# Joining the token stages of a two-layer transformer block and entering the next batch's tokens inside the last stage

**Trace summary.** The page is one execution under the profiler, slowest core; times in us unless marked ns, Lnnn a source line. Parts: engine busy times, 40 slices in busy tenths (PEclk is TensorE's granted clock), DMA queues, the critical chain, the costliest instruction groups (busy, mean ns, idle before and its releaser), DMA issues. The chain is left out here.

```text
span 3573.5 us, 54823 instructions
## 1 busy us (share of the span) xinstructions
PE 3126.1 (87%) x18400; PEld 2511.1 (70%) x18400; DVE 2182.5 (61%) x5525; ACT 1630.5 (46%) x2586; POOL 68.5 (2%) x122
## 2 busy tenths in 40 slices
PE   4999999977997999869849999999779979998698
PEld 4999999966775444448649999999667754444486
DVE  5667777765664677362556777777556637773635
ACT  3555555542222476533235555555422224666332
POOL 0000000000000100000000000000000000000000
PEclk9999999989998699989969999999899986999899
DMA  1000000011421000022110000000114110000121
GB/s 51 19 18 18 18 18 18 10 59 44 106 61 36 1 1 1 16 68 70 53 51 19 18 18 18 18 18 10 59 44 111 56 36 1 1 1 25 60 70 53
DMA packets 119011, 122.43 MB, mean 34 GB/s; under 512 B 24640, under 2 KB 82752, under 8 KB 118848
## 3 DMA queue, kind: packets, MB, share of 16 engines
q1 hardware_dynamic: 118848, 120.39, 11.4%
HBM read 103.59 MB, written 16.78 MB: 34 GB/s over the span
## 5 line engine op out<-in xcount | busy, mean ns | idle before, releaser
L549 PE MATMUL heads_fill<-heads_w,xT_hi 128*128 128x384 f32 x2048 | 531.3, 340 | 12.9 <-DVE heads_w L743 12.9
L586 PEld LDWEIGHTS heads_agg_ps<-heads_vn,heads_attn 128*128 128x128 f32 x4096 | 490.8, 192 | 25.2 <-DVE heads_attn L785 3.8
L586 PE MATMUL heads_agg_ps<-heads_vn,heads_attn 128*128 128x128 f32 x4096 | 493.3, 275 | 4.5 <-ACT heads_agg L677 2.4
L1029 PE MATMUL gu_gu<-xT_hi,gu_w 128*128 128x512 f32 x1408 | 449.4, 401 | 42.0 <-DVE gu_w L1083 42.0
L785 DVE TENSOR_TENSOR heads_attn<-heads_aff 128x1024 f32<-128x1024 f32 x256 | 313.3, 1224 | 252.0 <-PE heads_agg_ps L586 149.4
L1367 ACT ACTIVATE heads_ex<-heads_p 128x512 f32<-128x512 f32 (+3 forms) x768 | 335.6, 494 | 157.0 <-PE heads_p L1302 153.5
L549 PEld LDWEIGHTS heads_fill<-heads_w,xT_hi 128*128 128x128 f32 x2048 | 368.5, 190 | 16.3 <-DVE heads_w L743 13.7
L1029 PEld LDWEIGHTS gu_gu<-xT_hi,gu_w 128*128 128x128 f32 x1408 | 268.3, 191 | 108.7 <-issue 43.6
L549 PE MATMUL heads_fill<-heads_w,xT_lo 128*128 128x384 f32 x1024 | 344.3, 336 | 0.0
L664 ACT ACTIVATE heads_aff<-heads_sim,heads_hc 128x1024 f32<-128x1024 f32 x256 | 285.1, 1114 | 127.8 <-PE heads_sim L575 122.1
L637 ACT ACTIVATE heads_qkvg<-heads_fill 128x384 f32<-128x384 f32 x256 | 125.4, 490 | 419.7 <-PE heads_fill L549 419.7
(11 more groups left out here) (205 smaller groups left out, 4429.1 us busy)
## 6 DMA issues: line engine op xcount, KB each, us to landing
w_raw<-in_Wkv SPq DMA_DIRECT2D x32, 384.0 KB, 4.3
gu_raw_gu<-in_gu_words SPq DMA_DIRECT2D x22, 512.0 KB, 4.6
out_wraw<-in_Wo SPq DMA_DIRECT2D x40, 256.0 KB, 3.1
w_raw<-in_Wqg SPq DMA_DIRECT2D x32, 256.0 KB, 3.7
mid<-out_new SPq DMA_DIRECT2D x32, 256.0 KB, 2.0
down_x<-mid SPq DMA_DIRECT2D x32, 256.0 KB, 2.7
gu_sc_gu<-in_gu_scales SPq DMA_DIRECT2D x22, 256.0 KB, 4.4
gu_raw_down<-in_down_words SPq DMA_DIRECT2D x22, 256.0 KB, 3.3
```

The costliest lines, as they stand in the source:

```text
L549: mm = pe.matmul(out, xT[x][:, k, j * P:(j + 1) * P], w[y][:, k, :], start=(k == 0 and (x, y) == PAIRS[0]), stop=(k == KD - 1 and (x, y) = ...
L586: mm = pe.matmul(agg_ps[:, t, :], attn[j % 2][:, t * P:(t + 1) * P], vn[e][:, j, :], start=(j == 0 and t % HALF == 0), stop=(j == NT - 1), ...
L1029: mm = pe.matmul(gu_ps[c][a][:], w[e][y][:, k, a, :], xT[x][:, k, c * 512:(c + 1) * 512], start=(k == 0 and (x, y) == PAIRS[0]), stop=(k = ...
```

**Starting point.**

| what | value |
|---|---|
| time, median of 3 | 3574.89 us (3573.58 to 3576.36) |
| profiled execution: its time / its span | 3575.14 us / 3573.5 us |
| instructions | 54823 |
| TensorE matmul | 3126.1 us, 87% of the span |
| VectorE | 2182.5 us, 61% |
| ScalarE | 1630.5 us, 46% |
| mean granted TensorE clock | 0.928 |
| TensorE in gate/up, waits for weights (L1029 <- L1083) | 42.0 us in 4 waits |
| TensorE in the stage in, waits for hat (L274 <- L326) | 67.4 us in 16 waits |
| TensorE in out, waits for hat (L274 <- L326) | 55.6 us in 20 waits |
| TensorE in down, waits for hat (L274 <- L326) | 16.3 us in 4 waits |
| TensorE in qkv, waits for weights (L1151 <- L882) | 18.3 us in 3 waits |

**Reference program.**

```python
x = x + _layernorm(_L0_attn_ref(_layernorm(x), Wqg, Wkv, Wo, ls_iaw, ls_hws))          # 16 heads
x = x + _layernorm(_L0_ffn_ref(_layernorm(x), gate_up_packed, ..., down_scales))      # fp4 weights, 1408 wide, rms norm at its end
x = x + _layernorm(_L1_attn_ref(_layernorm(x), Wq, Wk, Wv, Wo))                       # 32 query heads in 8 groups, causal
x = x + _layernorm(_L1_ffn_ref(_layernorm(x), gate_w, up_w, down_w, gate_s, up_s, down_s))
# a feed-forward layer: h = silu(x @ gate.T) * (x @ up.T); y = h @ down.T
```

**Modification.** Gate/up 0, down 0 and qkv become one stage, and so do out 1, gate/up 1 and down 1, with one barrier at the end of each. Stages keep their barrier between heads and out, after out 0, and around the heads. `finish_tokens` now returns one program for each engine instead of a block, and calls an `extra` after each tile: in down 0 it loads and splits the qkv weights and runs the qkv projection of the first tiles before the last transposes; in out 1 it splits the first two gate/up weights and runs the first two gate/up items; in down 1 of the first batch it enters the tokens of the second. Entering tokens takes the moments of four tiles at a time and holds six tiles, in the first entry too. The first two gate/up tiles are taken in the order (0,0), (1,0), (0,1), (1,1) (tile, half of the tokens). Several buffers move: tiles of successive stages share memory by fixed addresses, the fp4 scales have one buffer instead of eleven, and the qkv weights two raw buffers instead of four. All loops over batches, tiles and gate/up steps are unrolled; only the loops inside heads 0 are kept. The functions `gate_up` and `layer1_qkv` become classes with nearly the same instructions per tile. The core of the diff, new lines:

```diff
+class EnterTokens:
...
+    def load(self, sp, t):
+        if t >= self.SLOTS:
+            sp.wait_ge(self.s_tr, t - self.SLOTS + 1)
+        sp.dma_start(self.x[t % self.SLOTS][:], self.x_in(t)).then_inc(self.s_load[t], 16)
...
+    def moments(self, dve, half):
+        link = Chain(dve, self.s_dve)
+        link.body(self.links)
+        tiles = range(half * NT // 2, (half + 1) * NT // 2)
+        cols = slice(half * NT // 2, (half + 1) * NT // 2)
+        for t in tiles:
+            dve.wait_ge(self.s_load[t], 16)
+            link.mark(dve.bn_stats(self.stats[:, t, :], self.x[t % self.SLOTS][:]))
+        link.settle()
+        dve.memset(self.spare[:], 0.0)
+        for t in tiles:
+            link.mark(dve.bn_aggr(self.mv[:, t, :], self.stats[:, t, :]))
+        link.settle()
+        rstd, var, tmp = self.rstd[:, cols], self.var[:, cols], self.tmp[:, cols]
+        link(dve.tensor_scalar(var, self.mv[:, cols, 1], LN_EPS, None, ALU.add))
+        rsqrt(link, dve, rstd, var, tmp)
+        dve.scalar_tensor_tensor(out=self.shift[:, cols], in0=self.mv[:, cols, 0], scalar=-1.0, in1=rstd,
+                                 op0=ALU.mult, op1=ALU.mult).then_inc(self.s_stat, 1)
+        self.links += link.count
...
+    def hat(self, act, t):
+        act.wait_ge(self.s_stat, 2 * t // NT + 1)
+        x = self.x[t % self.SLOTS]
+        act.activation(x[:], x[:], ACT.Identity, bias=self.shift[:, t:t + 1], scale=self.rstd[:, t:t + 1]).then_inc(self.s_hat, 1)
...
+        for t in range(NT):
+            products(t)
+            if more and t >= 2:
+                transposes(t - 2)
+            extra.tensor(pe, t)
+        if more:
+            transposes(NT - 2)
+        extra.tensor(pe, NT)
+        if more:
+            transposes(NT - 1)
+        extra.tensor(pe, NT + 1)
...
+class GateUp:
...
+    ITEMS = [(0, 0), (1, 0), (0, 1), (1, 1)] + [(i, c) for i in range(2, KI) for c in range(2)]
...
+    def item(self, pe, n, halves=(0, 1)):
+        i, c = self.ITEMS[n]
+        if halves[0] == 0:
+            pe.wait_ge(self.s_log, i + 1)
+            if n >= 2:
+                pe.wait_ge(self.s_h, n - 1)
+            if self.x_ready and n in (0, 2):
+                self.x_ready(pe, c)
+        for a in halves:
+            for k in range(KD):
+                for x, y in PAIRS:
+                    mm = pe.matmul(self.gu_ps[n % 2][a][:], self.w[i % 2][y][:, k, a, :], self.xT[x][:, k, c * 512:(c + 1) * 512],
+                                   start=(k == 0 and (x, y) == PAIRS[0]), stop=(k == KD - 1 and (x, y) == PAIRS[-1]))
+            mm.then_inc(self.s_mm, 1)
...
+            self.lo_down(dve, i)
+            if i == KI - 1 and last:
+                last(dve)
+            self.product(dve, 2 * i + 1)
...
+    def h_ready(self, eng, t, c):
+        eng.wait_ge(self.s_h, self.ITEMS.index((KI - 1, 0 if t < NT // 2 else 1)) + 1)
...
+class QkvProjection(Extra):
...
+    def tensor(self, pe, t):
+        if t == NT - 1:
+            self.project(pe, 0)
+        if t == NT:
+            self.project(pe, 1)
+        if t == NT + 1:
+            for i in range(2, NT):
+                self.project(pe, i)
+    def scalar(self, act, t):
+        if 1 <= t <= KD:
+            self.weights.split_hi_one(act, t - 1)
+        if t == NT:
+            self.read_q(act, 0)
+        if t == NT + 1:
+            for i in range(1, NT):
+                self.read_q(act, i)
+    def vector(self, dve, t):
+        if 1 <= t <= KD:
+            self.weights.split_lo_one(dve, t - 1)
+        if t == NT:
+            self.read_kv(dve, 0)
+        if t == NT + 1:
+            for i in range(1, NT):
+                self.read_kv(dve, i)
...
+class GateUpAhead(Extra):
...
+    def tensor(self, pe, t):
+        if t == NT - 1:
+            self.gu.item(pe, 0)
+        if t == NT:
+            self.gu.item(pe, 1, (0,))
+        if t == NT + 1:
+            self.gu.item(pe, 1, (1,))
+    def scalar(self, act, t):
+        if t == 1:
+            self.gu.hi_gu(act, 0)
+        if t == 4:
+            self.gu.hi_gu(act, 1)
+        if t == NT - 1:
+            self.gu.silu(act, 0)
+    def vector(self, dve, t):
+        if t == 1:
+            self.gu.lo_gu(dve, 0)
+        if t == 4:
+            self.gu.lo_gu(dve, 1)
+        if t == NT:
+            self.gu.product(dve, 0)
...
+class EnterAhead(Extra):
...
+    def sync(self, sp, t):
+        if t == -1:
+            for i in range(EnterTokens.SLOTS):
+                self.e.load(sp, i)
+        if t == 1:
+            self.e.fetch(sp)
+        if t == 4:
+            for i in range(EnterTokens.SLOTS, NT):
+                self.e.load(sp, i)
+    def tensor(self, pe, t):
+        for i in {2: (0, 1), 3: (2, 3), 6: (4, 5), 7: (6, 7)}.get(t, ()):
+            self.e.transposes(pe, i)
+    def scalar(self, act, t):
+        for i in {2: (0, 1), 3: (2, 3), 6: (4, 5), 7: (6, 7)}.get(t, ()):
+            self.e.xt_hi(act, i)
+        for i in {1: (0, 1), 2: (2, 3), 5: (4, 5), 6: (6, 7)}.get(t, ()):
+            self.e.hat(act, i)
+    def vector(self, dve, t):
+        for i in {2: (0, 1), 3: (2, 3), 6: (4, 5), 7: (6, 7)}.get(t, ()):
+            self.e.xt_lo(dve, i)
+        if t == 0:
+            self.e.moments(dve, 0)
+        if t == 5:
+            self.e.moments(dve, 1)
...
+        for b in range(B):
+            tag = "ab"[b]
+            first_head = head_weights(K["w_raw"], T["Wqg"], T["Wkv"], 0)
+            if b == 0:
+                with Stage(nc, "ina") as st:
+                    enter_first(nc, st, K, tile_of(x0, 0), first_head)
...
+            with Stage(nc, "ffn0" + tag) as st:
...
+                    @block.tensor
+                    def _(pe):
+                        gu.tensor(pe)
+                        down.tensor(pe)
...
+                    @block.scalar
+                    def _(act):
+                        gu.scalar(act, last=down.first_scalar)
+                        down.scalar(act)
...
+                    @block.sync
+                    def _(sp):
+                        weights.load(sp)
+                        out1.sync(sp)
+                        sp.dma_start(ds[:], T["down_s"].unsqueeze(0).to_broadcast([P, D])).then_inc(s_ds, 16)
+                        gu.sync(sp, begun=2)
+                        out1.stored(sp)
+                        down.sync(sp)
+                        down.stored(sp)
+                        if enter:
+                            enter.fetched(sp)
+                    @block.tensor
+                    def _(pe):
+                        out1.tensor(pe)
+                        gu.tensor(pe, begun=2)
+                        down.tensor(pe)
+                    @block.scalar
+                    def _(act):
+                        out1.first_scalar(act)
+                        out1.scalar(act)
+                        gu.scalar(act, begun=1, last=down.first_scalar)
+                        down.scalar(act)
+                    @block.vector
+                    def _(dve):
+                        out1.first_vector(dve)
+                        out1.vector(dve)
+                        gu.vector(dve, begun=1, last=down.first_vector)
+                        down.vector(dve)
...
```

More of the change, by code:

```diff
@@ new lines, in enter_first @@
+def enter_first(nc, st, K, x_in, prefetch):
+    e = EnterTokens(st, st, [st.ps(f"tr{i}") for i in range(2)], K, x_in, prefetch)
+    with nc.Block() as block:
+        @block.sync
+        def _(sp):
+            for t in range(4):
+                e.load(sp, t)
+            e.fetch(sp)
+            for t in range(4, NT):
+                e.load(sp, t)
+            e.fetched(sp)
+        @block.tensor
+        def _(pe):
+            for t in range(NT):
+                e.transposes(pe, t)
+        @block.scalar
+        def _(act):
+            e.hat(act, 0)
+            e.hat(act, 1)
+            for t in range(NT):
+                e.xt_hi(act, t)
+                if t + 2 < NT:
+                    e.hat(act, t + 2)
+        @block.vector
+        def _(dve):
+            e.moments(dve, 0)
+            e.xt_lo(dve, 0)
+            e.xt_lo(dve, 1)
+            e.moments(dve, 1)
+            for t in range(2, NT):
+                e.xt_lo(dve, t)
@@ L189, in finish_tokens @@
+Finish = namedtuple("Finish", "sync stored tensor first_scalar scalar first_vector vector s_xt_lo")
+def finish_tokens(st, mem, K, x_in, x_out, *, kc, src, w, y_ps, tr_ps=None, norm="layer", y_scale=None, more=True,
+                  weights=None, w_ready=None, src_ready=None, transpose=None, x_mem=None, hat_mem=None, extra=Extra()):
     ident, xT = K["ident"], K["xT"]
-    product = kc > 0
     chunks = ((0, (kc + 1) // 2), ((kc + 1) // 2, kc))
-    if product:
-        lhs = [[st.sb(f"lhs{c}{part}", [P, chunks[c][1] - chunks[c][0], P], F32R) for part in range(2)] for c in range(2)]
-        y_ps = [st.ps(f"y{i}") for i in range(2)]
@@ L195, in finish_tokens @@
[L195 to L200, removed]
```

(135 more changed lines are left out.)

887 lines of the change are left out of this document (412 added, 475 removed).

**Estimate beforehand.** TensorE was taken to bound the kernel, busy 3126 us, 87% of the span. Savings of 2*17 + 2*14 + 20 + 28 + 8 = 118 us, less 11 us for VectorE, gave 3468 us, range 3435 to 3505.

**Outcome.** New time over old: 0.9649, so faster.

The changed kernel takes 3451.89 us (median of 4 runs, 3451.27 to 3454.32) against 3575.62 us for the kernel before, measured beside it: a ratio of 0.9649, 95% interval 0.9628 to 0.9670, or 124 us less.

The account below looks back on a forecast made before the run.

Parts of the forecast that it names:

- down 0 into qkv, both batches: Join of down 0 and qkv: 16.7 us idle, about 3 us left idle; 17 us saved per batch.
- out 1 into gate/up 1, both batches: Join of out 1 and gate/up 1: 18.8 us idle, filled by gate/up items; 14 us saved per batch.
- gate/up into down, four joins: Starting operand splits before the last product removes nearly all idle time: 5 us each, 20 us in four joins.
- down 1 of batch 1 into the heads of batch 2: Between batches: 52 us gap becomes 15 us, transposes lengthen down by 9 us; saves 28 us, once.
- first entry by fours: First entry of tokens, taken four tiles at a time: another 8 us saved.
- given back by VectorE: VectorE's added work in down 0, out 1 and down 1 costs time: 11 us taken off the saving.
- The waits at the joins: TensorE's idle time at stage joins gets filled, leaving about 3 us at down 0 and 3.5 us at out 1.
- The clock: Down 0 into qkv: granted clock of 0.64 to 0.67 stretches the work by some 4 us.
- Slower by VectorE's delays: Rival: added VectorE work delays down and out tiles, 20 us in six stages, about 3590 us; slower by over 0.2%, chance 0.04.

Follow-up runs that it names:

- run 512: Not a follow-up run: in the sentence "Against it run 512 columns", run is a verb, and 512 columns run against a matmul's stationary tile.

**Why the prediction was right.**

Forecast were 3468 us and a saving of 107 us; measured were 3451.9 us and 124 us. The main cause is the one that was forecast: at the joins, where one stage ends and the next begins, TensorE now has work from the neighbouring stage. With all joins closed again by barriers and everything else kept, the kernel took 3554.0 us, 102 us more. By the traces 87 us of that lie outside heads 1, the attention heads of the second layer, whose code is the same in all these kernels and whose time varies by 10 us and more. So the overlap is worth 87 to 102 us of the 124. Outside heads 1, 31 us of the gain stayed with the joins closed, most of it from entering tokens four tiles at a time (8.4 us in the first batch, 11.0 us with down 1 before it in the second) and from a shorter gate/up 0 (2.9 and 2.5 us). Closed one group at a time, down 0's two joins were worth 53.7 us, out 1's two joins 39.4 us and the entry of the second batch 17.3 us, together 110 us; without heads 1 the traces give 47.3, 33.1 and 10.2 us, together 90.6 us against 87.3 us for all at once.

The terms one by one, by distances between TensorE's products in the traces of before and after, whose spans differ by 123.3 us:

| term | forecast saving, us | read from the traces, us |
|---|---|---|
| down 0 into qkv, both batches | 34 | 19.2 + 19.2 = 38.4 |
| out 1 into gate/up 1, both batches | 28 | 14.4 + 14.2 = 28.6 |
| gate/up into down, four joins | 20 | 4.2 + 4.2 + 4.8 + 4.8 = 18.0 |
| down 1 of batch 1 into the heads of batch 2 | 28 | 22.0 |
| first entry by fours | 8 | 8.5 |
| given back by VectorE | -11 | already in the first two rows |
| gate/up 0 shorter | 0 | 2.7 + 2.4 = 5.1 |
| heads 1 shorter, same code | 0 | 1.7 + 3.3 = 5.0 |
| last down 1 (batch 2) shorter | 0 | 1.7 |
| everything else | 0 | -4 |

The forecast came 16 us short of this sum. It had the joins of down 0 and out 1 16 us too low, with VectorE's 11 us taken off, and left out 12 us of smaller gains; it had the terms between the batches and from gate/up into down 8 us too high together, and left out 4 us lost elsewhere. Misses of opposite sign cancelled in part: to that extent the closeness of the total is luck.

- **The waits at the joins.** It was said that the idle time at a join, less about 3 us, could be taken as saved. It held: from the first down 0 product to the last qkv product the time fell from 123.7 to 104.4 us in the first batch and from 123.6 to 104.4 us in the second, and from the first transpose of out 1 to the first down 1 product from 205.4 to 186.3 us. The remaining wait at the transposes of down 0 is 0.92 us.
- **The clock.** It was said that work around the join of down 0 and qkv ran stretched at a granted clock of 0.64 to 0.67. After the change the clock is 1.00 in the stretches with down 0's last tiles and qkv. The transposes show it: four took 1.11 us after a wait of 5.09 us and 1.12 us after one of 3.01 us, where the clock was 0.57 and 0.50 (2 us from 1099 and from 1103 us), and take 0.66 and 0.60 us now, at 1.00 (1084.7 to 1086.7 and 1079 to 1081 us). This is part of the 30 us by which the busy time of the same 18400 matmuls fell. In the kernel before, the first qkv matmuls, behind 9.39 us of idle time, start 0.43 us apart at a granted clock of 0.50 (1113.88 to 1119.30 us), and later ones 0.227 us apart, with the clock at 0.96 from 1119.30 to 1125.00 us. The 0.67 of the whole stretch contains both.
- **VectorE gives some back.** The forecast took off 11 us for VectorE's added work. The cost is real: with the qkv weight splits in it, a down 0 tile takes 9.2 us instead of 8.5 us (five tiles between transposes, 1033.13 to 1079.07 us after, 1050.86 to 1093.57 before), and TensorE's waits for split operands in these tiles grow from 1.5 to 4.7 us. In out 1 it is 3.8 us a batch. That is 3.2 and 3.8 us a batch, 14 us in all without the down 1 that enters tokens, and with the joins closed both go back (8.5 us a tile, and 57.4 us up to out 1's sixth transposes). So this term was about right. Mis-sized were the two join terms beside it: net of VectorE's work they still gave 38.4 and 28.6 us, 67 us together, where 34 and 28 less 11, 51 us, had been counted.
- **Between the batches.** It was said that down 1 would grow by 9 us and the gap of 52.0 us between its last product and the first head product shrink to 15 us. From the last transposes on the gap is 14.4 us, but down 1 grew by 15.6 us, so this term gave 22.0 us and not 28. TensorE took its matmuls in the program's order: it waited 1.9 and 5.4 us for the next batch's normalised tokens, while down's own products stood behind them (in the longer wait, up to 1728.13 us, the first half of their operand had been split since 1722.05 us), and ran slower after each wait: a tile of 33 matmuls took 8.73 and 9.42 us, otherwise 7.6 us, and the granted clock was 0.53 from 1690.28 to 1692.50 us and 1.00 up to 1699, and again 0.50 from 1728 to 1732 us, 0.67 up to 1734 and 1.00 up to 1739. With the first four transposes one tile later and the later moments one tile earlier down 1 took 72.6 us. And not all of this term is overlap: with the second batch entered apart, but by fours, only 10.4 us came back.
- **Small gains and losses that weren't foreseen.** The new memory layout puts gate/up 0's weight tiles at a multiple of 64 bytes (178240 and on). Moved by 32 bytes, the two stages took 126.2 and 126.5 us instead of 122.7 and 123.1. Heads 1 was 5 us shorter, which can't be credited to the change: with the same code it took between 347.2 and 364.0 us in the profiled executions of eight kernels. The last down 1 was 1.7 us shorter, and with barriers around gate/up 1 it took 61.8 us again; the first batch's, with all joins closed, took 60.2 us in spite of its barriers, so that this gain belongs to the joins is likely and not shown. Lost were 1.5 and 1.4 us between the last qkv product and the first one of heads 1, and 1.7 us behind the last product; no run tells why.
- **Slower by VectorE's delays** was the rival to the forecast, with 20 us in each of six stages. The traces show 3 us in each down 0, 4 us in each out 1 (57.4 to 61.2 us up to its sixth transposes), and 7 us of waits for normalised tokens in the down 1 that enters them. The delays exist, but are a fraction of what the rival needed. Nor did the clock fall in heads 1: it was 0.86 and 0.87 in the two batches, in the kernel before 0.85 in both.
- **Straight code.** The forecast gave no time to the unrolled loops. Rightly, where it can be read apart: with the joins closed and the loops still unrolled, down 0 and qkv took 123.5 us, with loops 123.7 us.

**What to carry to other kernels.**

Where a tuned kernel is bound by one engine and made of stages with barriers, read the stretches at the stage joins: here filling them brought 87 to 102 us of 3576 us, though TensorE was busy 87% of the time. A tail that waits for a chain of small operations can be filled by a piece of the next stage that needs only early results, if its weights are loaded and split before: the waits of 5.09 and 3.01 us at the last transposes of down 0 became one of 0.92 us. Place the added work at least one tile behind what it waits for: TensorE kept the program's order in down 1 and waited 7.3 us at transposes placed too early; with the first four a tile later and the moments a tile earlier it was 0.3 us. And a long block on the helping engine should not stand ahead of a short operation that the bounding engine needs: with the 5.2 us block of moments ahead of a split, waits for split operands grew by 3.3 us.

**What the runs showed of the hardware that was not expected.**

**Moving gate/up 0's buffers by 32 bytes changed the distance of its matmuls.** The stationary tile of a matmul is here the 128x128 fp32r tile that TensorE loads for it (LDWEIGHTS in the profile): a weight tile in gate/up, the split tokens `lhs` in out and down. Against it run 512 columns. The addresses are what the kernels' allocations come to, the distances medians from start to start in the traces:

| stage, kernel | stationary tiles from byte | modulo 64 | median distance, us |
|---|---|---|---|
| gate/up 0, changed | 178240 | 0 | 0.227 |
| gate/up 0, buffers moved by 32 bytes | 178272 | 32 | 0.235 |
| gate/up 0, before | 191584 | 32 | 0.235 |
| gate/up 1, changed / before | 196768 / 147616 | 32 | 0.234 |
| out 0, changed / before | 190528 / 190528 | 0 | 0.227 |
| down 0, changed / before | 96320 / 141376 | 0 | 0.227 |
| down 1, changed / before | 161856 / 147520 | 0 | 0.227 |

In the moved kernel most distances in gate/up 0 are 0.231, 0.232 and 0.235 us; the granted clock was 1.00 from 903 to 1010 us there and in the changed kernel alike. The stage took 126.2 us instead of 122.7, 3% more. Only the first two rows differ by nothing but the move, which took the raw words and the values along and put the buffers allocated behind them 64 bytes on. The other rows fit, but that it is the place within 64 bytes that counts is my reading, not shown: no other offset was tried, and gate/up 1 was not moved. Out 1 says nothing on it, with waits between its tiles and the clock at 0.84 and 0.85.

**Heads 1 ran at a different clock from one profiled execution to the next.** Its work is the same in every kernel here, 2176 matmuls for each batch, and its time went with the granted clock: the shortest of the sixteen stretches in the eight profiled executions, 347.2 us, ran at 0.87 (second batch of the kernel with gate/up 0's buffers moved), the longest, 364.0 us, at 0.81. Bounds, length, busy us (instructions) of TensorE, its weight loads, VectorE, ScalarE and GpSimd, then granted clock and DMA over the stage, in the changed kernel, first and second batch:

```profile
1122.00:1474.00 352.00, 319.41 (x2176) 157.52 (x2176) 223.77 (x719) 215.51 (x481) 32.78 (x55) 0.86 0.00 1
...
```

```profile
2841.00:3191.00 350.00, 317.94 (x2176) 156.91 (x2176) 223.88 (x719) 215.28 (x481) 32.02 (x54) 0.87 0.00 1
...
```

and in the first batch of the kernel with all joins closed:

```profile
1146.00:1510.00 364.00, 335.11 (x2176) 161.92 (x2176) 224.45 (x718) 216.96 (x481) 32.12 (x54) 0.81 0.00 1
...
```

VectorE and ScalarE are busy for the same time within 1.7 us, TensorE for 16 to 17 us more at 0.81 than at 0.86 or 0.87. The second batch of that same execution took 351.7 us. This stage alone can hide or fake an effect of 10 us, so small effects were read from the stages that a kernel changes and not from its total. There is one profile for each kernel, so it is not shown whether the kernel around the stage or chance decides the clock, and its cause was not found.
